# Norm scalings, variance halves, the expert drain and the expert plan of a scan, attention and expert kernel

## The edit

- `norm_scale` of the first two norms leaves third 2 of its slot and goes to third 0 of the next slot, behind that slot's first scan on VectorE.
- On TensorE both halves of the variance go to third 1 (they were in thirds 1 and 2), and the means over the scan's sum go from third 2 to third 1 of slot 0. The wait for the values' inputs goes from third 0 to third 1 of slot 4, and the values' groups are dealt 0, 2, 2, 2, 2, 0 over the six thirds (2, 1, 2, 2, 1, 0 before).
- The expert drain runs tile by tile (tile 2, then 0, then 1): scaling, then addition, each with its count. TensorE's gate row waits for the first tile's addition alone, and the matmuls of the next half wait for their own tile. ScalarE's copy of the gate row waits for all scalings of the drain before.
- `PACE` has new numbers; its 250 pieces end with the last third (five thirds ahead of the end before).

```diff
-        KV_PARTS = (0, 2, 3, 5, 7, TT, TT)
+        KV_PARTS = (0, 0, 2, 4, 6, TT, TT)
-        PACE = (3, 4, 5, 9, 11, 13, 14, 16, 18, 20, 22, 24, 25, 27, 29, 30, 32, 34,
...
-                227, 229, 231, 233, 234, 236, 238, 240, 242, 246, 250, 250, 250, 250, 250)
+        PACE = (3, 4, 5, 9, 11, 13, 15, 17, 19, 21, 24, 25, 28, 29, 32, 33, 34, 36,
...
+                227, 228, 229, 230, 232, 233, 235, 236, 238, 239, 240, 241, 245, 247, 250)
+        DRAIN = (CT - 1,) + tuple(range(CT - 1))
@@ ScalarE
             def gate_row(b, ec):
                 act.wait_ge(gbc_full, b * E_B + (ec + 1))
+                if b * E_B + ec:
+                    act.wait_ge(y_scale, (b * E_B + ec) * CT)
                 act.activation(gbc[:], banks(PY + CT - 1), ACT.Copy).then_inc(gbc_copy, 1)
@@ VectorE, expert_out
-                y, t = banks(PY, CT).rearrange("p (t n) -> p t n", t=CT), x1[:, :, chunk * HALF:(chunk + 1) * HALF]
-                for o in range(CT):
-                    ins = dve.scalar_tensor_tensor(out=y[:, o, :], in0=y[:, o, :], scalar=b2_sb[:, o, ec // NH:ec // NH + 1],
-                                                   in1=gbc[:], op0=ALU.add, op1=ALU.mult)
-                ins.then_inc(y_scale, 1)
-                dve.wait_ge(y_scale, g + 1)
-
-                dve.wait_ge(y_read, g + 1)
-                dve.tensor_tensor(t, t, y, ALU.add).then_inc(y_read, 1)
+                for i, o in enumerate(DRAIN):
+                    y, t = banks(PY + o), x1[:, o, chunk * HALF:(chunk + 1) * HALF]
+                    dve.scalar_tensor_tensor(out=y, in0=y, scalar=b2_sb[:, o, ec // NH:ec // NH + 1],
+                                             in1=gbc[:], op0=ALU.add, op1=ALU.mult).then_inc(y_scale, 1)
+                    dve.wait_ge(y_scale, g * CT + (i + 1))
+
+                    dve.wait_ge(y_read, g * CT + (i + 1))
+                    dve.tensor_tensor(t, t, y, ALU.add).then_inc(y_read, 1)
@@ VectorE, side
                 if part == 0:
...
+                    if m == 2:
+                        norm_scale(b * 3, x1)
...
+                    if m == T_KV:
+                        norm_scale(b * 3 + 1, xln)
...
                 if part == 2:
-                    if m == 1:
-                        norm_scale(b * 3, x1)
-                    if m == T_NORM:
-                        norm_scale(b * 3 + 1, xln)
@@ TensorE, side
                 if part == 0:
-                    if m == T_KV:
-                        pe.wait_ge(wq_full, b * 32 + 32)
-                        pe.wait_ge(ln_out, b * (3 * NH) + 2 * NH)
...
                 if part == 1:
+                    if m == 0:
+
+                        pe.wait_ge(acc_done, b * (K * N * CT) + (K * N * CT + CT))
+                        pe.wait_ge(y_read, b * (E_B * CT) + 1)
+                        for s in range(NH):
+                            norm_mean(PY, acc, s)
                     if m == 1:
-                        norm_var(b * 3, xln, 0)
+                        for s in range(NH):
+                            norm_var(b * 3, xln, s)
                     if m == T_NORM:
-                        norm_var(b * 3 + 1, tmp, 0)
+                        for s in range(NH):
+                            norm_var(b * 3 + 1, tmp, s)
+                    if m == T_KV:
+                        pe.wait_ge(wq_full, b * 32 + 32)
+                        pe.wait_ge(ln_out, b * (3 * NH) + 2 * NH)
...
                 if part == 2:
-                    if m == 0:
-
-                        pe.wait_ge(acc_done, b * (K * N * CT) + (K * N * CT + CT))
-                        pe.wait_ge(y_read, b * E_B + 1)
-                        for s in range(NH):
-                            norm_mean(PY, acc, s)
-                    if m == 1:
-                        norm_var(b * 3, xln, 1)
...
-                    if m == T_NORM:
-                        norm_var(b * 3 + 1, tmp, 1)
@@ TensorE, gate_row and expert_second
-                pe.wait_ge(y_read, ec + 1)
+                if ec:
+                    pe.wait_ge(y_read, (ec - 1) * CT + 2)
                 pe.matmul(banks(PY + CT - 1), ident[0:NE, e:e + 1].broadcast_to([NE, P]),
                           gt[:, chunk * HALF:(chunk + 1) * HALF], start=True, stop=True).then_inc(gbc_full, 1)
...
                 if p == 0 and o == CT - 1:
 
                     pe.wait_ge(gbc_copy, ec + 1)
+                elif p == 0 and ec:
+                    pe.wait_ge(y_read, (ec - 1) * CT + (o + 3))
```

More of the change, by code:

```diff
@@ L396, in store @@
             def store(b):
-                sp.wait_ge(y_read, b * E_B + (E_B + 1))
+                sp.wait_ge(y_read, (b + 1) * (E_B * CT) + 1)
                 sp.dma_start(out[bass.ds(b, 1)].rearrange("b (t p) l -> p (b t) l", p=P), x1[:]).then_inc(out_done, 16)
```

## The computation

```python
def reference(x, ...):
    # layer 0: group norm, selective scan in four directions, norm over channels, gelu
    x = x + _L0_conv_ref(_gn(x), ...)
    # layer 1: causal attention over the 1024 positions, then experts, top 2 of 4
    t = _to_tokens(x)
    t = t + _L1_attn_ref(_ln_t(t), Wq, Wk, Wv)
    t = t + _L1_ffn_ref(_ln_t(t), gate_w, gate_b, w1, b1, w2, b2)
    return _from_tokens(t, x)

def step(h, inp):                       # the scan, 1024 steps, k directions, n states
    dtt, ut, bt, ct = inp
    dA = jnp.exp(dtt[..., None] * A)
    h = h * dA + (dtt * ut)[..., None] * bt[:, :, None, :]
    y = jnp.einsum('bkdn,bkn->bkd', h, ct)
    return (h, y)

def _L1_ffn_ref(x, gate_w, gate_b, w1, b1, w2, b2):
    probs = jax.nn.softmax(jnp.einsum('bsd,de->bse', x, gate_w) + gate_b)
    masked = probs of the top 2 experts, divided by their sum
    h = jax.nn.gelu(jnp.einsum('bsd,edh->ebsh', x, w1) + b1, approximate=False)
    y = jnp.einsum('ebsh,ehd->ebsd', h, w2) + b2
    return jnp.einsum('bse,ebsd->bsd', masked, y)
```

## Where the time went without the edit

| | |
|---|---|
| time, median of 3 | 4279.63 us (4279.49 to 4280.75) |
| profiled execution | 4277.73 us |
| its span in the trace | 4275.9 us |
| busy: PE, DVE, ACT, POOL | 81%, 75%, 47%, 71% |
| 1770 to 2710 us (940 us): PE, DVE, ACT, POOL busy | 782.30, 827.83, 545.02, 813.53 us |
| 842 to 856 us (norms of image 0): PE, DVE busy | 0.71, 11.79 us |
| 3800 to 4276 us (the last experts alone): PE, DVE busy | 466.30, 30.64 us |
| granted clock of TensorE in these three stretches | 0.90, 0.58, 0.99 |

### Profiler output for the unedited kernel

One profiled execution on the slowest core, in us unless ns is written; L12 is line 12 of the kernel. 1 busy time (PEld: TensorE's weight loads), 2 busy tenths in 40 slices (PEclk: granted clock), 3 DMA queues, 4 the chain that ended last, 5 costly groups with the idle time before them and its releaser, 6 DMA issues.

```text
span 4275.9 us, 26856 instructions
## 1 busy us (share of the span) xinstructions
PE 3467.7 (81%) x9129; PEld 1617.1 (38%) x9240; DVE 3215.1 (75%) x2030; ACT 2017.5 (47%) x2105; POOL 3023.8 (71%) x1422
## 2 busy tenths in 40 slices
PE   5666666477998999487998997688999895899999
PEld 2222222145334334154343342363333332644443
DVE  5999999989888888989888889898888894100000
ACT  2434344354665657455655565455656553211111
POOL 3888788789888889798888898798889893000000
PEclk8777778778999999688999998798999997999999
DMA  2111111111232223112232232112222231012222
GB/s 81 54 44 50 44 44 60 50 35 57 99 102 94 94 97 104 59 40 79 97 108 82 98 114 84 45 62 80 94 99 98 94 106 36 23 52 74 74 76 72
DMA packets 79409, 316.22 MB, mean 74 GB/s; under 512 B 9245, under 2 KB 16285, under 8 KB 79273
## 3 DMA queue, kind: packets, MB, share of 16 engines
q1 hardware_dynamic: 79272, 314.51, 21.8%
HBM read 306.55 MB, written 7.93 MB: 74 GB/s over the span
## 4 chain that ended last, share of the span: by engine, by line
PE 36%; DVE 29%; ACT 16%; issue 10%; POOL 8%; DMA 0%; SPq 0%; DVEq 0%; POOLq 0%; another core or an unknown queue 0%; ACTq 0%
DVE h L1017 17%; PE ps L1521 12%; PE ps L1539 11%; ACT ps L653 6%; DVE dbu L1002 6%; POOL h L512 5%; POOL acc L533 3%; ACT L653 3%; PE ps L1253 3%; ACT hid L792 2%; PE ps L1385 2%; ACT L792 2%; PE ps L1417 2%; PE ps L1438 1%; DVE ps L1154 1%
## 5 line engine op out<-in xcount | busy, mean ns | idle before, releaser
L1017 DVE TENSOR_TENSOR_SCAN h<-ps,dbu 128x1024 f32<-128x1024 f32 x768 | 1756.5, 2287 | 198.2 <-ACT ps L653 151.9
L512 POOL TENSOR_TENSOR h<-h,cbc 128x1024 f32<-128x1024 f32 (+1 forms) x768 | 1522.1, 1987 | 441.9 <-DVE h L1017 440.0
L653 ACT ACTIVATE ps<-dt,ch 128x1024 f32<-128x1024 f32 x768 | 858.7, 1118 | 1427.3 <-DVE h L1017 1425.3
L533 POOL TENSOR_TENSOR acc<-acc,h 128x1024 f32<-128x1024 f32 x602 | 1425.7, 2381 | 103.3 <-DVE h L1029 71.4
L1539 PE MATMUL ps<-hid,ring 128*128 128x512 f32 x2304 | 1090.6, 614 | 5.4 <-issue 2.1
L1521 PE MATMUL ps<-xln,ring 128*128 128x512 f32 x2304 | 1044.8, 597 | 27.3 <-ACT dt L643 17.7
L1002 DVE TENSOR_TENSOR dbu<-dtu,ps 128x1536 f32<-128x1536 f32 (+2 forms) x576 | 898.4, 1560 | 118.8 <-PE ps L1350 107.6
L1539 PEld LDWEIGHTS ps<-hid,ring 128*128 128x128 f32 x2304 | 450.8, 197 | 544.1 <-issue 520.2
L1521 PEld LDWEIGHTS ps<-xln,ring 128*128 128x128 f32 x2304 | 438.9, 192 | 549.5 <-issue 517.1
L792 ACT ACTIVATE hid<-ps,b_sb 128x512 f32<-128x512 f32 x384 | 254.5, 685 | 447.0 <-PE ps L1521 445.2
L1385 PE MATMUL ps<-h,ident 128*128 128x512 f32 x512 | 351.9, 828 | 102.2 <-POOL h L512 102.2
(11 more groups left out here) (135 smaller groups left out, 2132.3 us busy)
## 6 DMA issues: line engine op xcount, KB each, us to landing
ring<-in_wpk SPq DMA_DIRECT2D x192, 768.0 KB, 4.2
cbc<-c_rows SPq DMA_DIRECT2D x256, 512.0 KB, 3.7
spare<-in_x SPq DMA_DIRECT2D x7, 1536.0 KB, 8.3
out<-x SPq DMA_DIRECT2D x4, 1536.0 KB, 7.5
ring<-qk_rows SPq DMA_DIRECT2D x4, 576.0 KB, 5.9
ring<-in_wqkv SPq DMA_DIRECT2D x4, 576.0 KB, 6.9
tmp<-in_gmat SPq DMA_DIRECT2D x4, 448.0 KB, 3.4
u<-in_x SPq DMA_DIRECT2D x1, 1536.0 KB, 8.1
```

What stands on the lines that cost most here:

```text
L512: pool.tensor_tensor(h[:, j, first:], h[:, j, first:], cbc[:, n % 2, first:], ALU.mult).then_inc(hc_done, 1)
L533: pool.tensor_tensor(acc[:, j, :], so_far[:, j, :], h[:, j, :], ALU.add).then_inc(acc_done, count)
L653: act.activation(banks(DA, 2), dt[:, k % 2, j, :], ACT.Exp, scale=nega[:, j, n + k * N:n + k * N + 1]).then_inc(da_done, 1)
L1017: dve.tensor_tensor_scan(rev(h[:, j, :], k), rev(banks(DA, 2), k), rev(dbu[:, n % 2, j, :], k), 0.0, ALU.mult, ALU.add).then_inc(scan_done, 1)
```

## A guess before measuring

VectorE was taken as the fuller engine beside image 1 to 3's scans (827.83 of 940 us, TensorE 782.30). The sum was 4279.6 - 20 + 7 + 3 - 4, about 4266 us, range 4242 to 4288.

## On the chip

Slower: a run takes 0.57% more time than it did.

The changed kernel takes 4304.13 us (median of 5, 4301.89 to 4305.31) against 4279.93 us (4279.49 to 4280.75): a ratio of 1.0057, with an interval of 1.0046 to 1.0068. It is slower by 24.2 us; 4266 us were forecast, with a range up to 4288.

What follows compares the result with a forecast made beforehand.

Steps and rivals of the forecast that it cites:

- the drain by tiles: Expert drain: some 20 us of TensorE's waits leave the path; 24 drains of 0.29 us more give back 7.
- the norm moves: Norms: decay wait about 1 us more in six places, VectorE's products held back 1 to 2 us; together plus 3.
- the new plan: Expert pieces over the slots: using the last five thirds too spreads the experts more evenly, minus 4 us.
- The last image's experts: Experts of the last image, alone on TensorE and hardly waiting: only the last drain counts, 0.3 us more.
- The way to the slower side: Whole kernel about 4300 us: drain waits merely move, longer drains cost 7 us, norms 18 us; slower given 0.13.

## Afterwards

### Why the prediction was wrong

The forecast was 4266 us, by four terms: the drain by tiles minus 20 plus 7, the norm moves plus 3, the new plan minus 4.

- **The plan** is the step that failed, and the main cause of the 24.2 us. It was taken to spread the experts more evenly and to bring 4 us, "an estimate without a row of its own". With the new plan alone the kernel took 4310.4 us against 4278.4: 32.0 us slower; and on top of the tile-wise drain it cost 31.1 us. Its premise does not hold: of the 43 slots from 19 to 61 the old plan has 27 with five expert pieces, 2 with four and 12 with six, the new one 16, 9 and 17. Nor does it use five thirds more at the end: the old plan's last four pieces stood in the fifth third from the end, and four thirds were empty. The prediction took VectorE for the fuller engine from the mean over 940 us; in single slots it was TensorE, busy for 11.95 of 12.00 us in slot 28 with five pieces. There a sixth piece made the slot 14.2 us long. Over three images the ten slots with one piece more took 36.8 us more, and the six with one piece fewer took 8.6 us more as well; the other 29 slots up to slot 61 gave back 21.3. This account by slots is read from the traces and was not tried by a run.
  Two more kernels tried parts of the plan. Its last five slots, put back as they were, gave 14.3 us by the median (4296.1 us), 9.7 of it in these slots themselves; the runs of that kernel spread from 4281.59 to 4300.38 us. Five slots in which three expert pieces stood in TensorE's queue ahead of the C row (the product that spreads the C values, which VectorE needs), dealt more evenly over their thirds, gave 7.3 us (4303.1 us). VectorE's wait for the C row fell from 35.6 to 22.3 us, but the changed slots and those behind them came out 4.5 us longer in the trace, so the 7.3 us are not shown to come from that wait. And in slot 32 the granted clock of TensorE was 0.54, behind a slot 31 left lighter than before, and the first piece took 5.30 instead of 2.74 us; that the light slot was the reason was not tried by itself.
- **The norm moves** were right in mechanism and mis-sized by a factor of more than four. Both effects were named: VectorE now waits for the decay too, and the variances and means hold back the second row product. In slots 1 and 2 they are waits of 2.19 and 2.97 us in place of one of 2.55 us. But the 3 us that were written down are less than the sum of their own parts: six places of about 1 us are 6 us before the row products' 1 to 2 us are added, and only "a little" was to come back. With the norm moves alone the kernel took 4292.06 us, 13.7 more. The values' wait of 24.1 us did shrink to 6.2 us, and that gave nothing to see: slots 0 to 7 of each image were still 4.9 to 5.4 us longer.
- **The drain by tiles** was right in its direction and in its first term: with it alone the kernel took 4258.47 us, 19.9 less, where 13 were forecast, and TensorE's waits for the drain fell from 28.6 to 8.0 us, where 20 us were to go. The second term was too small: a drain on VectorE was taken to grow from 4.00 to 4.29 us, 7 us in all, and grew from 3.85 to 4.25 us, 9.6 in all. That the kernel gained more than the difference of the two has no cause shown.
- **The last image's experts**, run alone, were to change by 0.3 us only. What lies behind slot 62 of image 3, the last slot with its pieces and the tail, grew by 2.1 us; with the drain by tiles alone it grew by 0.4, near the forecast, and the rest was not taken apart.
- **The way to the slower side** that was named (4300 us) came near the measured time by luck: its first half, that the drain's waits merely move, was false, and its norm term of 18 us was near the measured 13.7. The plan, which did it, is not in it.

So the change holds one gain of 19.9 us and two losses of 13.7 and 32.0 us. The norm moves and the plan each lose with the other parts as before, and each loses about as much on top of the others (14.6 and 31.1 us).

### What to carry to other kernels

When filler work is dealt into slots, price each slot by the engine that fills it, and not by the mean over all: here VectorE was the fuller engine by the mean, but TensorE was busy for 11.95 of 12.00 us in a slot of five pieces, and a sixth made it 14.2 us, while a slot relieved of one was no shorter. Look too at what stands right behind each gap in that engine's queue: here a row product of 0.38 us stood behind three pieces, and VectorE lost 3.28 us, with two ahead of it 0.52 us. And follow such a gain to the next slots: most of this one was lost again in slot 33. Moving an operation behind the next one helps only if that next one is ready; here the next scan waited for the same ScalarE queue (2.19 us), and the move took away the work that had covered it. A change with several parts is to be priced part by part: here slots 8 to 58 looked untouched in the two traces, because minus 23.4 and plus 24.5 us met there.

### What the runs showed of the hardware

One and the same slot lasted 12.5 or 17.5 us, depending on TensorE's granted clock. Slot 41 with the new plan alone, images 1, 2 and 3 (us, busy of PE, PEld, DVE, ACT, POOL, then granted clock):

```profile
1415.40:1432.90 17.50, 17.40 (x25) 6.42 (x26) 12.50 (x9) 9.19 (x9) 13.16 (x7) 0.61 0.15 43
2358.70:2371.20 12.50, 11.69 (x27) 4.58 (x28) 12.40 (x8) 8.91 (x9) 9.32 (x5) 1.00 0.31 106
3283.90:3296.40 12.50, 11.71 (x27) 4.60 (x28) 12.40 (x9) 9.19 (x9) 10.32 (x6) 1.00 0.31 104
```

The pieces are the same in all three. At 0.61 TensorE was busy for the whole slot and set its length; at 1.00 VectorE did. In slot 58 the same kernel had 15.9 us at 0.68 in images 1 and 2, where the kernel before had 12.2 us at 1.00. A short dip can pass without a cost: with the drain by tiles beside the same plan slot 41 took 12.5 us at 0.86 in all three images, and the kernel before took 12.2 us at 0.72 in image 3's slot 58. So the slot's own pieces do not decide whether a long dip comes, and the traces do not show what does: up to the moment at which the clock fell in image 1's slot 41, TensorE had been busy for 7.84 of 11.2 us, and up to the same place in image 2, where it did not fall, for 7.36 of 11.0. The Trainium skill, "TensorE: Matmul & The Clock Gate", section "HAM oscillation — how this bites in real kernels", describes a kernel in which each wait of TensorE for a transfer lets the gate close, so that the next group of matmuls starts at the lower rate. Slot 32 agrees in kind: a clock of 0.54 behind a stretch with 4.35 of 9 us busy; the two images of slot 41 do not bear it out or refute it.

VectorE's product of two SBUF operands of 1024 elements (L993) took 1.20 us in one place and 2.24 us in another of the same slot. Over the 48 of them its mean was 1595 ns before and 1698 ns with the new plan alone, 4.9 us more in all, with no change to the instruction; what slows it was not tested.
